# Row flags by matmul instead of GpSimd, the gate's exponential by GpSimd pow, and the gelu table asked for after the last exponential

## Chip, cores, metric

The kernel runs as one program on the 8 cores of one Trainium2 chip. Each core computes one batch row (256 tokens of 128 features) of the same network and no core speaks to another. The time is that of the slowest core, in device microseconds.

Engine names: PE is TensorE (matmuls), DVE VectorE, ACT ScalarE, POOL GpSimd, SP SyncE, which here only issues DMA transfers.

## What is computed

Four layers follow one another, on the stream `x` and a context stream `c`. In outline, cut to what matters:

```python
def _L0(x, c, tgt_mask, src_mask):         # decoder layer, both attentions masked
    score = where(mask == 0, -inf, q @ k.T / sqrt(8)); attn = softmax(score)
    sa = mha(x, x, tgt_mask); h = layernorm(x + sa)
    ca = mha(h, c, src_mask); h2 = layernorm(h + ca)
    return layernorm(h2 + relu(h2 @ f1) @ f2)
def _L1(x, c): ...                         # two attentions whose key counts come from the data, feed-forward
def _L2(x, c): ...                         # c: linear attention (encoder). x: linear attention on itself, then on c
def _L3(x, c):                             # two attentions, then a mixture of experts
    vals, idx = top_k(h @ rw.T + rb, 2); gates = softmax(vals)
    return x + sum_k gates[k] * (gelu(h @ fc1[idx_k] + b1) @ fc2[idx_k] + b2)
```

With 16 heads of 8 features, `softmax` of a row whose mask is all zero is not a number; the kernel must give NaN in those rows. The scores of masked places get -1e30, so the kernel marks fully masked rows by an extra factor, `row_nan`, which is 0 or NaN.

## The kernel before, in words

The program is a list of some 470 steps, each with a name and a kind. Steps of stream s0 carry `x`; steps of s1 are side work that s0 needs later: keys and values of the context, the whole encoder layer of the third layer, casts and stacks of keys. Names: `a0` to `a5` are the six attentions (a0, a1 in the first layer; a2, a3 in the second; a4, a5 in the last). Inside one, `m` are maxima of scores, `s` their split into two bfloat16 parts on POOL (`HL`), `n` the turn of these parts by PE into `MT`, `e` scores with the maximum subtracted and their exponential on ACT, `v` values, `r` the division. Heads 8 to 15 get their maxima into the stacked queries by a DMA, `SQ<-MT`. `le` is the encoder's linear attention: `lek`, `leq` make positive features (matmul, `LM` on DVE, exp on ACT, `LK` or `LQ` on DVE), `lekv` and `leo` the product and the output, `let` and `le` its output projection; `ffe` is its feed-forward, `n6` and `n7` its two normalisations (stats, then `centre`, which reads the matmul's bank). `ls` and `lc` are the decoder's two linear attentions, `d0` the turn of `X` between them.

A function `plan()` places the steps one by one at build time. It estimates how long each takes from the table `LASTS` (microseconds by engine), prefers the step with the longest work behind it, and treats a change between exp and gelu (`TABLE_OF`) as a cost. `follows` ties one step behind another. Every engine then runs its part of the list in that one order, so a number in the table decides where side work stands. PE's results of most steps go to two wide PSUM banks (`W`), used by turns: a step waits until the one before the last has been read. Ahead of a turn behind a normalisation, PE runs ten dummy matmuls (`SA<-max_pick,identb`, line 959) while it has nothing to do.

The places that the change touches. POOL's `mask_nan` (lines 1588 to 1599) compares both masks with zero, multiplies along the rows by halves in eight steps and makes `row_nan`, before its first `HL`. ACT's `logits` (1468 to 1472) is the exponential of the gate's difference `GD`. The gelu table is loaded by ACT when the first expert's gelu comes (1484). Weight rows `ROW` (1796 KB) are loaded by SP in the first attention (875).

Of the kernel before, what the change touches and what calls it, by code (L numbers as in the profile page):

```python
# [29 lines left out]
MASKED = -1e30  # L30
HUGE = 3e38

# [88 lines left out]
    "lin_out": [("PE", 0.8), ("DVE", 0.8)], "logits": [("PE", 0.3), ("DVE", 1.0), ("ACT", 0.3)],  # L121
# [61 lines left out]
def uses(kind, p):  # L183
# [43 lines left out]
    if kind == "mask_nan":  # L227
        return {"mask_nan": 1}, []
# [68 lines left out]
def program_steps():  # L297
# [21 lines left out]
    def attention(n, w, bias, mask, lengths, needs, rows=(), with_keys=()):  # L319
# [29 lines left out]
        for g in range(GROUPS + 4):  # L349
# [94 lines left out]
    add("mask_nan", "mn", ["x"], 1)  # L444
    add("masks", "masks", ["mb"], 1)
    follows["masks"] = "a0m0/3"
# [219 lines left out]
def build(nc, x, ctx, mask0, mask1, mats, expert_mats, cols, rows, fc2_bias, out):  # L666
# [8 lines left out]
    with ExitStack() as stack:  # L675
# [25 lines left out]
        minus_half = sb("minus_half", [128, TT])  # L701
        exp_loaded = sb("exp_loaded", [128, 1])
# [53 lines left out]
        mask_vis = EXPERT[:, 0, 0:2, :]  # L756
# [88 lines left out]
        with nc.Block() as block:  # L845
# [92 lines left out]
            def _(pe):  # L938
# [48 lines left out]
                def masks(st):  # L987
# [3 lines left out]
                    for m in range(2):  # L991
# [6 lines left out]
                        last.then_inc(wide_full, 1)  # L998

# [319 lines left out]
                kinds = {"turn": turn, "masks": masks, "key_rows": key_rows, "queries": queries, "keys": keys,  # L1319
# [12 lines left out]
            def _(act):  # L1332
# [135 lines left out]
                def logits(st):  # L1468
# [9 lines left out]
                def expert(st):  # L1478

                    if st.e < EXPERTS:  # L1480
                        for c in range(CHUNKS):
# [8 lines left out]
                         "lin_k": lin_k, "lin_q": lin_q, "logits": logits, "gates_turn": gates_turn,  # L1490
                         "expert": expert}
                for st in steps:
                    if st.kind in kinds:
                        kinds[st.kind](st)

            @block.gpsimd
            def _(pool):
# [58 lines left out]

                def affine(st):
# [30 lines left out]
                def mask_nan(st):  # L1588

                    pool.wait_ge(masks_loaded, 32)  # L1590
                    link(pool.tensor_scalar(mask_vis[:, :, :], mask_in[:, :, :], 0.0, None, ALU.is_equal))
                    for width in (128, 64, 32, 16, 8, 4, 2, 1):
                        vis = mask_vis[:, :, :].rearrange("p m (t k) -> p (m t) k", t=QT)
                        last = pool.tensor_tensor(vis[:, :, 0:width], vis[:, :, 0:width], vis[:, :, width:2 * width],
                                                  ALU.mult)
                        link(last)
                    nan = row_nan[:, :, :].rearrange("p m t -> p (m t)")
                    link(pool.tensor_scalar(nan, vis[:, :, 0], HUGE, None, ALU.mult))
                    pool.tensor_scalar(nan, nan, HUGE, 0.0, ALU.mult, ALU.mult).then_inc(sem["mask_nan"], 1)

                kinds = {"mask_nan": mask_nan, "stats": stats, "affine": affine, "prebias": prebias,
# [6 lines left out]
            def _(dve):  # L1608
# [21 lines left out]
                dve.memset(pairs(PQ[:, :, :, :].rearrange("p a o t -> p (a o) t")), 0.0).then_inc(picked_cleared, 1)  # L1630
                link(dve.memset(minus_half[:, :], -0.5))
# [43 lines left out]
                def masks(st):  # L1675

                    for m in range(2):
                        bank = wide(st.w + m)[:, :].bitcast(bf16)
                        dve.tensor_copy(mask_k[:, m, :, :].rearrange("p t k -> p (t k)"), bank[:, 0:QT * SEQ]) \
                           .then_inc(sem["mask_turned"], 1)  # L1680

# [451 lines left out]
```

## Time and profile before

| | us |
|---|---|
| median of 3 runs | 323.88 (323.01 to 324.9) |
| the profiled execution | 321.71 |
| its span, on core 1, the slowest | 319.9 |
| spans of the eight cores | 316.5 to 319.9 |
| outside the span (321.71 - 319.9) | 1.8 |
| PE busy | 257.6, 81% |
| DVE busy | 171.1, 53% |
| ACT busy | 123.6, 39% |
| POOL busy | 54.2, 17% |

The profile lists each instruction of one execution on the slowest core, with start and duration, the engine's idle time before it and what ended that idle time. PE's granted clock has two levels, shown as 1.00 (2.4 GHz) and 0.50 (1.2 GHz). PE is busy most of the time, but that share holds the dummy matmuls. What an edit is worth has to be read at its own place.

### The profile page before, as it was taken

Reading aid. Unit: us, or ns where it says so; the run is one execution under the profiler, and the core shown is the slowest. Engines: PE = TensorE matmul, PEld = TensorE weight load, DVE = VectorE, ACT = ScalarE, POOL = GpSimd, SP = SyncE. Lnnn points to the kernel's source line nnn. Section 1 sums busy time; section 2 is a strip of 40 time slices with the busy share of each in tenths; the row PEclk is TensorE's granted clock in tenths of the full one; section 3 lists DMA queues with packets and bytes.
Section 4 is the critical chain, followed back from the end, with each engine's and each line's share of the span. In section 5 each row is a group of like instructions: output and inputs, shape, how many; then the busy total and the mean of one; then the engine's idle time right before and its main releaser. Section 6 shows DMA issues by size and latency. Waiting matters only on the chain. (4 is left out here: it accounts for less than half of the span.)

```text
span 319.9 us, 5172 instructions; the slowest of 8 cores (316.5 to 319.9 us)
## 1 busy us (share of the span) xinstructions
PE 257.6 (81%) x1777; PEld 157.5 (49%) x1777; DVE 171.1 (53%) x585; ACT 123.6 (39%) x252; POOL 54.2 (17%) x133
## 2 busy tenths in 40 slices
PE   5759877798887997669988577968897699869996
PEld 2425444354454774345444345434443354347885
DVE  6577347963537955678475543346933583332111
ACT  4634632264324463215712112114571237154442
POOL 7860102110331102001024120120100010000000
PEclk9998999799997999787999997987999769999999
DMA  6169101400001400140000000001400100000000
GB/s 144 44 204 342 81 2 47 136 3 1 22 4 42 142 3 0 29 132 0 3 12 12 2 0 1 0 2 42 141 1 0 27 0 3 1 0 2 0 0 18
DMA packets 10209, 13.15 MB, mean 41 GB/s; under 512 B 1104, under 2 KB 7368, under 8 KB 10056
## 3 DMA queue, kind: packets, MB, share of 16 engines
q1 hardware_dynamic: 10040, 12.79, 13.4%
q8 instruction: 15, 0.25, 0.3%
q14 instruction: 10, 0.08, 0.1%
q10 hardware_dynamic: 144, 0.04, 0.1%
HBM read 10.27 MB, written 0.13 MB: 33 GB/s over the span
## 5 line engine op out<-in xcount | busy, mean ns | idle before, releaser
L1427 ACT ACTIVATE P<-ST 128x512 f32<-128x512 f32 (+1 forms) x96 | 52.3, 579 | 33.1 <-PE ST L1147 20.4
L959 PE MATMUL SA<-max_pick,identb 128*128 128x512 bf16 x154 | 39.3, 384 | 0.0
L1880 DVE TENSOR_REDUCE NEG<-SA 128x2 f32<-128x512 f32 x48 | 30.4, 683 | 5.6 <-PE SA L1101 5.6
L1101 PE MATMUL SA<-PK,PQ 128*128 128x256 bf16 (+1 forms) x96 | 19.0, 295 | 11.2 <-DVE NEG L1876 5.2
L1554 POOL TENSOR_TENSOR RS<-MV,minus_half 128x2 f32<-128x2 f32 x15 | 10.6, 705 | 101.0 <-DVE MV L1702 101.0
L1184 PE MATMUL W<-P,V 128*32 128x256 f32 (+1 forms) x384 | 24.9, 376 | 3.0 <-ACT P L1427 2.9
L1876 DVE CUSTOM_DVE_ANT_0 HB<-SA,mask_q 128x256 f32<-128x256 f32 x64 | 23.1, 420 | 4.7 <-PE SA L1101 4.3
L1885 DVE COPY OG<-W 128x256 f32<-128x256 f32 x24 | 10.2, 425 | 25.7 <-PE W L1184 25.7
L1584 POOL TENSOR_SCALAR HL<-NEG 128x8 bf16<-128x8 f32 x24 | 5.7, 236 | 101.8 <-DVE NEG L1880 58.3
L1306 PE MATMUL ST<-XT,EXPERT 128*128 128x256 f32 x64 | 19.5, 392 | 2.8 <-ACT HB L1484 2.0
L959 PEld LDWEIGHTS SA<-max_pick,identb 128*128 128x128 bf16 x154 | 15.3, 99 | 11.7
L1405 ACT ACTIVATE PQ<-W,ones_row 64x512 bf16<-64x512 f32 x20 | 13.6, 682 | 18.7 <-PE W L1045 18.5
L1484 ACT ACTIVATE HB<-ST,COL 128x256 f32<-128x256 f32 x32 | 15.0, 475 | 14.9 <-PE ST L1306 14.8
L1101 PE MATMUL SA<-SK,SQ 126*128 126x256 bf16 (+1 forms) x96 | 20.1, 314 | 0.0
L1129 PE MATMUL ST<-PQ,PK 128*128 128x256 bf16 x96 | 20.0, 288 | 0.0
L1312 PEld LDWEIGHTS W<-EXPERT,HB 128*128 128x128 f32 x128 | 18.8, 191 | 1.8 <-issue 0.3
L1312 PE MATMUL W<-EXPERT,HB 128*128 128x128 f32 x128 | 19.0, 275 | 0.2 <-issue 0.2
L2019 DVE SCALAR_TENSOR_TENSOR X<-W,G,X 128x128 f32<-128x128 f32 x16 | 4.9, 346 | 26.3 <-PE W L1312 26.3
L1433 ACT ACTIVATE MT<-W 128x256 bf16<-128x256 bf16 x24 | 8.8, 383 | 24.8 <-PE W L1158 16.5
L1147 PE MATMUL ST<-MT,max_pick 128*128 128x512 bf16 x40 | 17.0, 426 | 1.0 <-ACT MT L1433 0.8
L1101 PEld LDWEIGHTS SA<-PK,PQ 128*128 128x128 bf16 x96 | 7.8, 102 | 20.3 <-DVE NEG L1876 6.3
L1045 PE MATMUL W<-Q,select_q 128*128 128x256 bf16 x72 | 14.4, 347 | 3.3 <-issue 1.4
(253 smaller groups left out, 445.6 us busy)
## 6 DMA issues: line engine op xcount, KB each, us to landing
EXPERT<-in_expert_mats SPq DMA_DIRECT2D x8, 512.0 KB, 5.2
ROW<-in_rows SPq DMA_DIRECT2D x1, 1796.0 KB
SQ<-Q SPq DMA_DIRECT2D x36, 32.0 KB
MAT<-in_mats SPq DMA_DIRECT2D x2, 512.0 KB, 7.4
MAT<-in_mats SPq DMA_DIRECT2D x1, 768.0 KB, 13.0
MAT<-in_mats SPq DMA_DIRECT2D x1, 704.0 KB, 7.7
SK<-K SPq DMA_DIRECT2D x18, 32.0 KB
MAT<-in_mats SPq DMA_DIRECT2D x1, 516.0 KB, 12.4
```

The lines of the kernel that those rows point to most:

```text
L959: pe.matmul(SA[0][:, :], identb[:, :], max_pick[:, :, :].rearrange("p j c -> p (j c)"), start=True, stop=True)
L1045: last = pe.matmul(bank[:, i * T:(i + 1) * T], select[:, part, 2 * st.g + i, :], parts[:, part, :], start=(part == 0 and i == 0), stop=(pa ...
L1101: last = pe.matmul(bank[:, at:at + n_keys], query[:, qt * 128:(qt + 1) * 128], key[:, 0:n_keys], start=True, stop=st.mask != "causal", ski ...
L1129: last = pe.matmul(bank[:, at:at + n_q], key[:, kt * 128:(kt + 1) * 128], query[:, first:SEQ], start=(kt == 0 and st.mask not in (0, 1)), ...
L1147: last = pe.matmul(bank[:, :].rearrange("p (k q) -> p k q", k=QT), max_pick[:, j, :], MT[:, g, :].unsqueeze(1).to_broadcast([128, QT, SEQ] ...
L1184: last = pe.matmul(bank[32 * j:32 * j + 32, first:SEQ], v[:, kt, at:at + PV_ROWS], P[:, *probs(g, j, kt * SEQ, SEQ - first)], start=(kt == ...
L1306: pe.matmul(ST[n % EXP_BANKS][:, 0:T], EXPERT[:, 0, e, c * 128:(c + 1) * 128], XT[0][:, :], start=True, stop=True).then_inc(prob_full, 1)
L1312: last = pe.matmul(bank[:, t * 128:(t + 1) * 128], HB[0][:, (e - 1) % 2, d, t * 128:(t + 1) * 128], EXPERT[:, 1, e - 1, d * 128:(d + 1) * ...
L1427: act.activation(P[:, *probs(st.g, st.k, 0, used)], ST[n % EXP_BANKS][:, 0:used], ACT.Exp, scale=ATTN_SCALE).then_inc(sem["prob"], 1)
L1484: act.activation(HB[0][:, st.e % 2, c, :], ST[n % EXP_BANKS][:, 0:T], ACT.Gelu, bias=col("M_fb1", st.e * CHUNKS + c)).then_inc(sem["prob"], 1)
L1876: ins = dve.tensor_tensor_reduce(out=masked_scores[:, 2 * (n % 2) + qt, :], in0=tile[:, qt, :], in1=mask_q[:, st.mask, qt, :], scale=1.0, ...
L1880: ins = dve.tensor_reduce(dst, tile, AX.X, ALU.max)
```

## The change

`mask_nan` leaves POOL. Eight small matmuls of the turned mask with a column of ones sum it along the keys into a wide bank, and DVE compares the sum with the value that a fully masked row has. The step stands behind `a0e0/3` in `follows` and is placed behind `a0e1/3`; `a0r0` needs it. `a0ks0` now follows the mask's bits. The gate's exponential moves from ACT to POOL as e to the power `GD`, so `TABLE_OF` has no exponential behind the last attention, and ACT runs one gelu on a single column right behind the last exponential, which draws the table load there.

```diff
-    "lin_out": [("PE", 0.8), ("DVE", 0.8)], "logits": [("PE", 0.3), ("DVE", 1.0), ("ACT", 0.3)],
+    "lin_out": [("PE", 0.8), ("DVE", 0.8)], "logits": [("PE", 0.3), ("DVE", 1.0), ("POOL", 0.7)],
...
-    "mask_nan": [],
+    "mask_nan": [("PE", 0.5), ("DVE", 0.5)],
 }
-TABLE_OF = {"exps": "Exp", "lin_q": "Exp", "lin_k": "Exp", "logits": "Exp", "expert": "Gelu"}
+TABLE_OF = {"exps": "Exp", "lin_q": "Exp", "lin_k": "Exp", "expert": "Gelu"}
...
+                if (n, e) == ("a0", 0):
+                    needs.append("mn")
...
-    add("mask_nan", "mn", ["x"], 1)
+    follows["a0ks0"] = "mb"
     add("masks", "masks", ["mb"], 1)
+    add("mask_nan", "mn", ["masks"], 1)
+    follows["mn"] = "a0e0/3"
...
+                                last = pe.matmul(bank[:, at:at + 1], mask_k[:, m, kt, qt * 128:(qt + 1) * 128],
+                                                 ones[:, 0:1], start=(at + kt == 0), stop=(kt == QT - 1),
+                                                 skip_group_check=True)
+                    last.then_inc(wide_full, 1)
...
-                    act.wait_ge(sem["gate_diff"], st.end["gate_diff"])
-                    act.activation(GE[:, :], GD[:, :], ACT.Exp).then_inc(sem["gate_exp"], 1)
...
+                    if st.name == f"a5e{GROUPS - 1}/{GROUP - 1}":
+                        act.activation(exp_loaded[:, :], q_fill[:, :], ACT.Gelu)
...
+                    pool.wait_ge(sem["gate_diff"], st.end["gate_diff"])
+                    pool.tensor_tensor(GE[:, :], euler[:, :], GD[:, :], ALU.pow).then_inc(sem["gate_exp"], 1)
...
-                    link(pool.tensor_scalar(mask_vis[:, :, :], mask_in[:, :, :], 0.0, None, ALU.is_equal))
-                    for width in (128, 64, 32, 16, 8, 4, 2, 1):
...
+                    dve.tensor_scalar(nan, w[:, 0:2 * QT], ALL_MASKED, HUGE, ALU.is_le, ALU.mult) \
+                       .then_inc(sem["nan_read"], 1)
```

With the table's new numbers and needs, `plan()` lists the steps in another order from the start on. Much of stream s1 moves forward. Three places (line numbers of the changed kernel are some 20 higher).

The third attention's set-up on DVE. Before, from the keys' parts (`K`) to the count of keys that are not zero (`NZ`, `LEN`):

```order
L1799 TENSOR_TENSOR Q<-QR,Q 128x256
L1794 TENSOR_TENSOR KR<-W,K 128x256
L1797 CAST K<-KR 128x256
L1799 TENSOR_TENSOR K<-KR,K 128x256
L1829 TENSOR_SCALAR NZ<-W 16x256
L1836 TENSOR_REDUCE LEN<-NZ 16x1
```

and now:

```order
L1818 TENSOR_TENSOR Q<-QR,Q 128x256
L1813 TENSOR_TENSOR KR<-W,K 128x256
L1816 CAST K<-KR 128x256
L1818 TENSOR_TENSOR K<-KR,K 128x256
L1967 MEMSET LV 128x2
L1959 TENSOR_SCALAR LM<-W 128x256
L1961 SCALAR_TENSOR_TENSOR LK<-W,LM 128x256
L1848 TENSOR_SCALAR NZ<-W 16x256
```

The encoder's features `LM` and `LK`, and the memset of `LV`, all of step `lek`, have come in ahead of `NZ`.

The fourth attention's body on DVE. `NEG` are maxima, `OG` the first values. Before:

```order
L1961 TENSOR_SCALAR KVB<-block_sum,W 128x8
L1880 TENSOR_REDUCE NEG<-SA 128x2 x5
L1846 TENSOR_SCALAR len_nan<-W 128x16
L1847 TENSOR_SCALAR len_nan<-len_nan 128x16
L1880 TENSOR_REDUCE NEG<-SA 128x2 x7
L1885 COPY OG<-W 128x256
L1880 TENSOR_REDUCE NEG<-SA 128x2
```

and now:

```order
L1801 TENSOR_SCALAR V<-V,M 128x16x8 x2
L1899 TENSOR_REDUCE NEG<-SA 128x2 x12
L1717 BN_STATS BN<-W 128x6 x2
L1721 BN_AGGR MV<-BN 128x2 x2
L1741 SCALAR_TENSOR_TENSOR R<-W,MV,ROW 128x128 x2
L1865 TENSOR_SCALAR len_nan<-W 128x16
L1866 TENSOR_SCALAR len_nan<-len_nan 128x16
L1810 SCALAR_TENSOR_TENSOR KR<-W,COL,K3S 128x256
L1816 CAST K3S<-KR 128x256
```

Statistics and centre of the encoder's first normalisation (`BN`, `MV`, `R<-W`), and the last layer's key parts (`KR`, `K3S`), have come in between the maxima; on PE the second turn of `HL` now stands behind a step that takes the bank which `R<-W` reads.

The decoder's second linear attention on PE, from its queries (`W<-XT,MAT`) over the encoder's feed-forward (`W<-MAT,HB`), stacks of keys (`W<-K3S`), values (`W<-MAT,KT`), the turn of the encoder's result `CC`, its features (`W<-MAT,ET`) and `W<-LV,LK` to the output `W<-KVB,LQ`. Before:

```order
L1240 MATMUL W<-XT,MAT 128x256
L1225 MATMUL W<-MAT,HB 128x128 x4
L1045 MATMUL W<-K3S,select_k 128x256 x6
L1193 MATMUL W<-MAT,KT 128x128 x2
L1045 MATMUL W<-K3S,select_k 128x256 x6
L984 MATMUL W<-identf,CC 128x128 x2
L1193 MATMUL W<-MAT,ET 128x128 x4
L1250 MATMUL W<-LV,LK 128x129 x2
L959 MATMUL SA<-max_pick,identb 128x512 x2
L1260 MATMUL W<-KVB,LQ 128x136 x2
```

and now:

```order
L1261 MATMUL W<-XT,MAT 128x256
L992 MATMUL W<-identf,CC 128x128 x2
L1214 MATMUL W<-MAT,ET 128x128 x4
L1271 MATMUL W<-LV,LK 128x129 x2
L967 MATMUL SA<-max_pick,identb 128x512 x2
L1281 MATMUL W<-KVB,LQ 128x136 x2
```

The feed-forward, both stacks and the values no longer stand between queries and output; they stand some steps earlier.

## Rows read from the trace of the kernel before

**Rows 1.** the page, busy time by engine, and the chain's shares by engine

```profile
PE 257.6 (81%) x1777; PEld 157.5 (49%) x1777; DVE 171.1 (53%) x585; ACT 123.6 (39%) x252; POOL 54.2 (17%) x133
PE 20%; issue 9%; DVE 6%; ACT 2%; POOL 1%; POOLq 0%; DVEq 0%
```

**Rows 2.** timeline of POOL at the start: start us, us, engine, line, operation, operands, count

```profile
13.36 2.80 POOL L1591 TENSOR_SCALAR EXPERT<-HB 128x1024 f32<-128x1024 int32 x1
16.24 4.19 POOL L1594 TENSOR_TENSOR EXPERT<-EXPERT 128x512 f32<-128x512 f32 x8
...
21.11 0.24 POOL L1584 TENSOR_SCALAR HL<-NEG 128x8 bf16<-128x8 f32 x1
```

**Rows 3.** timeline of PE in the first attention, bracket: idle before, and its releaser

```profile
21.70 0.28 PE L1158 MATMUL W<-identb,HL 128*128 128x128 bf16 x2 [1.81 <-POOL HL L1585]
...
34.18 0.39 PE L1129 MATMUL ST<-SQ,SK 128*128 128x256 bf16 x2 [1.05 <-DMA SQ<-MT]
```

**Rows 4.** timeline of SP: the issue of SQ<-MT, first attention and third

```profile
28.78 5.22 SPq L918 DMA_DIRECT2D SQ<-MT  x2
...
112.02 0.70 SPq L918 DMA_DIRECT2D SQ<-MT  x1
```

**Rows 5.** timeline of PE between first and second attention: the ten dummy matmuls

```profile
46.99 2.32 PE L959 MATMUL SA<-max_pick,identb 128*128 128x512 bf16 x10
```

**Rows 6.** timeline of DVE: third attention's set-up, and the feature map elsewhere

```profile
99.17 0.41 DVE L1829 TENSOR_SCALAR NZ<-W 16x256 f32<-16x256 f32 x1
...
101.52 0.69 DVE L1858 CAST PK<-W 128x512 bf16<-128x512 f32 x1 [0.82 <-PE W L1051]
...
174.65 0.42 DVE L1940 TENSOR_SCALAR LM<-W 128x256 f32<-128x256 f32 x1 [1.45 <-PE W L1193]
...
175.55 0.42 DVE L1942 SCALAR_TENSOR_TENSOR LK<-W,LM 128x256 f32<-128x256 f32 x1 [0.48 <-ACT LM L1456]
```

**Rows 7.** timeline of DVE and PE: fourth attention's body; statistics and centre elsewhere

```profile
149.19 1.35 DVE L1880 TENSOR_REDUCE NEG<-SA 128x2 f32<-128x512 f32 x2 [0.31 <-PE SA L1101]
...
149.64 0.39 PE L1158 MATMUL W<-identb,HL 128*128 128x128 bf16 x4
...
150.55 0.39 PE L1147 MATMUL ST<-MT,max_pick 128*128 128x512 bf16 x1 [0.30 <-ACT MT L1433]
...
171.67 0.49 DVE L1698 BATCH_NORM_STATS2 BN<-W 128x6 f32<-128x128 f32 x2
...
172.58 0.61 DVE L1722 SCALAR_TENSOR_TENSOR R<-W,MV,ROW 128x128 f32<-128x128 f32 x2 [0.19 <-DVE MV L1702]
```

**Rows 8.** timeline of PE and DVE: second decoder linear attention and the turn before

```profile
184.63 2.32 PE L959 MATMUL SA<-max_pick,identb 128*128 128x512 bf16 x10
186.79 0.38 PE L984 MATMUL W<-identf,X 128*128 128x128 f32 x2
...
194.23 1.13 PE L1193 MATMUL W<-MAT,ET 128*128 128x128 f32 x8 [0.56 <-ACT ET L1368]
...
199.95 0.17 DVE L1969 TENSOR_SCALAR LZ<-W 128x16 f32<-128x16 f32 x1 [1.47 <-PE W L1260]
```

**Rows 9.** windows of all engines: span, busy and count each, PE clock, DMA share, GB/s

```profile
196.70:200.10 3.40, 3.32 (x12) 2.26 (x12) 0.62 (x4) 0.00 (x0) 0.00 (x0) 0.50 0.01 2
```

**Rows 10.** timeline of all engines: end of the last attention to the first expert

```profile
276.51 0.47 ACT L1438 ACTIVATE XT<-W,COL 128x256 f32<-128x256 f32 x1 [3.14 <-PE W L1202]
...
279.14 0.72 POOL L1554 TENSOR_TENSOR RS<-MV,minus_half 128x2 f32<-128x2 f32 x1 [11.57 <-DVE MV L1702]
...
282.00 1.54 PE L1306 MATMUL ST<-XT,EXPERT 128*128 128x256 f32 x6
...
283.08 1.28 ACT L1484 ACT_TABLE_LOAD   x1
...
284.38 1.74 ACT L1484 ACTIVATE HB<-ST,COL 128x256 f32<-128x256 f32 x4
...
290.00 0.61 DVE L2019 SCALAR_TENSOR_TENSOR X<-W,G,X 128x128 f32<-128x128 f32 x2 [4.97 <-PE W L1312]
```

More of the change, by code:

```diff
@@ L10 @@
 from contextlib import ExitStack
+import math
 import numpy as np
@@ L30 @@
 MASKED = -1e30
+ALL_MASKED = 255.5 * float(np.array([np.array([MASKED], np.float32).view(np.uint32)[0] + 0x8000 & 0xFFFF0000], np.uint32)
+                           .view(np.float32)[0])
 HUGE = 3e38
+EULER = math.e
 TWO_ONES = float(np.array([0x3F803F80], np.uint32).view(np.float32)[0])
@@ L227, in uses @@
     if kind == "mask_nan":
-        return {"mask_nan": 1}, []
+        return {"nan_read": 1, "mask_nan": 1}, [("nan_read", 1)]
     if kind == "masks":
@@ L701, in build @@
         minus_half = sb("minus_half", [128, TT])
+        euler = sb("euler", [128, TT])
         exp_loaded = sb("exp_loaded", [128, 1])
@@ L998, in masks, with mask_nan @@
                         last.then_inc(wide_full, 1)
+                def mask_nan(st):
+                    pe.wait_ge(sem["mask_turned"], by["masks"].end["mask_turned"])
+                    bank = wide(st.w)
+                    for m in range(2):
+                        for qt in range(QT):
+                            at = m * QT + qt
+                            for kt in range(QT):
+                                last = pe.matmul(bank[:, at:at + 1], mask_k[:, m, kt, qt * 128:(qt + 1) * 128],
+                                                 ones[:, 0:1], start=(at + kt == 0), stop=(kt == QT - 1),
+                                                 skip_group_check=True)
+                    last.then_inc(wide_full, 1)
                 def key_rows(st):
@@ L1317, in expert @@
                         last.then_inc(wide_full, 1)
-                kinds = {"turn": turn, "masks": masks, "key_rows": key_rows, "queries": queries, "keys": keys,
+                kinds = {"turn": turn, "masks": masks, "mask_nan": mask_nan, "key_rows": key_rows, "queries": queries, "keys": keys,
                          "vals": vals, "stack": stack, "lengths": lengths, "no_keys": no_keys, "maxima": maxima, "negatives": negatives, "exps": exps,
@@ L1587, in _ @@
                 pool.wait_ge(dve_consts, 100)
-                def mask_nan(st):
-                    pool.wait_ge(masks_loaded, 32)
-                    link(pool.tensor_scalar(mask_vis[:, :, :], mask_in[:, :, :], 0.0, None, ALU.is_equal))
-                    for width in (128, 64, 32, 16, 8, 4, 2, 1):
[L1593 to L1601, printed above, removed]
+                kinds = {"stats": stats, "affine": affine, "prebias": prebias, "logits": logits,
                          "neg_split": neg_split}
@@ L1680, in masks, with mask_nan @@
                            .then_inc(sem["mask_turned"], 1)
+                def mask_nan(st):
+                    w = wide(st.w)
+                    nan = row_nan[:, :, :].rearrange("p m t -> p (m t)")
+                    dve.tensor_scalar(nan, w[:, 0:2 * QT], ALL_MASKED, HUGE, ALU.is_le, ALU.mult) \
+                       .then_inc(sem["nan_read"], 1)
+                    dve.wait_ge(sem["nan_read"], st.end["nan_read"])
+                    dve.tensor_scalar(nan, nan, HUGE, 0.0, ALU.mult, ALU.mult).then_inc(sem["mask_nan"], 1)
                 def double(st):
@@ L2021, in expert @@
                     ins.then_inc(sem["expert_mixed"], 1)
-                kinds = {"mask_bits": mask_bits, "masks": masks, "double": double, "stats": stats, "normalise": normalise, "centre": centre,
+                kinds = {"mask_bits": mask_bits, "mask_nan": mask_nan, "masks": masks, "double": double, "stats": stats, "normalise": normalise, "centre": centre,
                          "blend": blend, "mask_bias": mask_bias, "rowmask": rowmask, "nonzero": nonzero,
```

6 lines of the change are left out of this document (3 added, 3 removed).

## Prediction

> **What bounds the kernel now.** I read the busy times first, then the chain of work that ended last, then the timeline at each place where the change moves something. PE is busy for 81% of the span, but the chain gives PE's own work only 20% beside 9% of issue and 6% of DVE [rows 1]: the kernel is a chain of short hand-offs between PE, DVE, ACT and POOL. POOL at 17% is no bound by itself. It matters where a single step of it is late, and there is one such place, at the start. So each part below is costed at its own hand-off, and the parts are added: the steps of `x` follow one another, so a delay in one is passed on unless the next waits for something else that is later still.
>
> **The flags of masked rows.** POOL compares for 2.80 us and multiplies for 4.19 us, and its first `HL` starts only at 21.11 [rows 2]. PE then waits 1.81 us for it, turning `HL` at 21.70 [rows 3]. Without the tree the turn comes 1.8 us earlier. Then the gain meets the next wait. The first scores that use the stacked queries (34.18) come after 1.05 us of waiting for the transfer `SQ<-MT` [rows 3]. SP issues it at 28.78 and spends 5.22 us on two issues, while the third attention's one issue takes 0.70 us [rows 4]. The difference is what else is in flight: the load of `ROW`, 1796 KB, was issued ahead of it. If the transfer lands when `ROW`'s packets are through, an earlier turn only makes PE wait longer there: gain 0. If it lands a fixed time behind its issue, the gain is 1.8. I take 0, since PE already waits for it, with the issue stretched, and keep -1.8 for the range. The added work is eight matmuls one column wide and two DVE operations on 128x4; the nearest row for such a small operation is 0.17 us, writing `LZ` [rows 8], so some 0.4 us on DVE and, for PE, less than the 1.13 us of eight matmuls 128 wide [rows 8]. They stand in the same stretch in front of that wait and cost 0 as long as it is there, up to +0.5 if it is gone.
>
> **Between the first and the second attention.** The context's turn leaves this place, so PE comes earlier to the ten dummy matmuls, which run 46.99 to 49.31 [rows 5] while the normalised rows are there before they end. By what was in front of them, one turn and its hand-over, I put this at -0.45 (an estimate; between 0 and -0.6).
>
> **The third attention's set-up.** `lek` moves in ahead of `NZ`. DVE's path over `LM`, ACT's exp and `LK` takes from 174.65 to 175.55 + 0.42 = 175.97, 1.32 us [rows 6], and all of it now stands in front of `NZ` at 99.17, for which the key count waits, and with it the first maxima. PE has eight more matmuls there, 1.13 us [rows 8]. If PE's part lies beside DVE's work the cost is 1.3; if all adds up it is 1.32 + 1.13 = 2.4. I take +1.8, the middle, since the bank wait ties the two together in part. This is no mere shift: where `lek` stood before it lay beside DVE work on the way to the next layer.
>
> **Four small hand-offs.** In the turns before the second and third layers' steps and the two feed-forwards, a side step now stands between the normalised rows and PE's turn: a blend or feature operation of 0.42 us, or a cast of 0.69 [rows 6]. At one operation each this is 0.4 + 0.45 + 0.7 + 0.45 = +2.0 (0 if each hides behind the dummy matmuls, +2.8 at 0.69 each).
>
> **The fourth attention.** Its set-up loses `lekv` and a hop over ACT: -0.9 by two operations of 0.42. In its body DVE now makes `n6`'s statistics and centre behind the 14th maximum, and the second turn of `HL` on PE needs the bank that the centre reads. The maximum ends at 149.19 + 1.35 = 150.54; statistics to the end of the centre take 171.67 to 173.19, 1.52 us; so the turn, at 149.64 before, comes at 152.06, or 151.15 with the 0.9. Behind it stand the key matmuls that now come between its two halves, and then the first `ST<-MT` (150.55 before) comes at some 152.95 [rows 7]. What waits behind the turn on PE is the whole second group of exponentials. I take +2.5 net. It is +1 if the maxima move earlier by more than I assume, and +3.4 if the 0.9 is not gained.
>
> **The decoder's linear attentions.** Here the side chain was late. After `d0` at 186.79, PE did the encoder's feed-forward, two stacks and the values before it came to `CC`'s features at 194.23, and `LZ`, the end, came at 199.95 [rows 8]. In the new order the features follow the queries and one turn. With `d0` 0.4 later (before, it stood behind dummy matmuls that ran from 184.63 [rows 8], which hide what moves ahead of it), the features come at about 190.2. From there to `LZ` the chain takes 199.95 - 194.23 = 5.72, so `LZ` comes at 195.9: -4.05. Of that chain, the stretch from 196.7 to 200.1 ran at a clock of 0.50 [rows 9]; at the full clock it would be a further us shorter, -5.1. I take -4.6, the middle.
>
> **The experts.** The table load, 283.08 to 284.36, stands between PE's first scores, which start at 282.00, and the first gelu at 284.38 [rows 10]. Behind the last exponential ACT is idle for 3.14 us, up to 276.51 [rows 10], which hides the 1.28 us and the small gelu. Then the gelu waits only for PE's first scores, ready at about 282.63: -1.7 (at least -1.3, the load alone). The row shows the gelu 0.02 us behind the end of the load. The Trainium skill, in "ScalarE: Activation LUTs", section "What ACT_TABLE_LOAD costs", counts a drain of about 1.38 us beside a load of 1.28; by that the sum would be some 1 us lower, but no drain shows behind the load in this row. The pow on POOL takes 0.72 us [rows 10], against an exp on ACT of some 0.2; the gate is needed at 290.00 [rows 10], over 4 us after it is ready, so the half us more is hidden by the first expert's matmuls. Were that cover gone, it would cost +0.5.
>
> **Sum.** 0 - 0.45 + 1.8 + 2.0 + 2.5 - 4.6 - 1.7 = -0.45. Against the profiled execution that is 321.71 - 0.45 = 321.3. The median of the runs, 323.88, lies 2.2 above that execution, so I forecast 323.88 - 0.45 = 323.4: **no change that can be told**. About 0.5%, 1.6 us, is what a measurement of this kernel can tell from no change.
>
> **Rivals.**
> Faster. The `SQ<-MT` transfer lands with its issue and the first 1.8 are kept, and the fourth attention's turn costs only +1: -0.45 - 1.8 - 1.5 = -3.75, 320.1. For it: on the cores that do not wait for that transfer, nothing else stands behind POOL. Against it: the slowest core does wait, and a slower neighbour sets the time. Chance 0.30.
> Slower. PE stands idle longer in front of `SQ<-MT` and in front of the second turn in the fourth attention. After stretches in which PE had little to do, this trace shows the clock at 0.50, as from 196.7 to 200.1, where PE was busy 3.32 of 3.40 us [rows 9]. Such a stretch costs up to half its busy time, 1.66 us. Two new ones give -0.45 + 3.3 = +2.85, 326.7; one gives 325.1, still inside what can't be told. It decides from the point where the new idle time is as long as that ahead of the stretches that are there. For it: two waits of 2 to 3 us. Against it: dummy and real matmuls on either side. Chance 0.27. The Trainium skill, in "TensorE: Matmul & The Clock Gate", section "The HAM clock gate", says that the clock goes to 1.2 GHz when the engine has been idle and comes back with sustained work, which speaks against any new wait on PE; the row agrees as to the level.
> The change does not do what it says: the load stays in front of the first gelu, or the gate comes late. Then -1.7 is lost: +1.25, 325.1, inside no change.
>
> **How the numbers follow.** No change, 323.4, has 0.43, and its own range, from the ends of the terms that are likeliest to move, is 321.9 to 325.5. Faster has 0.30, slower 0.27. The range for 8 in 10 reaches to both rivals' times but not past them: 320.0 to 326.8.
>
> **What would show it.** Right: PE's first `HL` turn near 19.9 and the first `ST<-SQ,SK` still near 34; `NZ` later against the first maxima by 1.3 to 2.4; a wait of PE for DVE's centre ahead of the fourth attention's second turn, 2 us long; `LZ` about 4.6 earlier behind `d0`; no table load between the gate and the first gelu. Wrong: `ST<-SQ,SK` well ahead of 33, or stretches at 0.50 behind the new waits, or a turn in the fourth attention that waits for maxima and not for the centre.

## The result

| | us (median) | ratio to the kernel before |
|---|---|---|
| the kernel before, 4 runs | 323.82 (323.01 to 324.9) | 1 |
| the changed kernel, 4 runs | 330.9 (328.07 to 332.28) | 1.0204, interval 1.0107 to 1.0301 |

The changed kernel is slower by some 7 us, where 0.45 us faster was forecast and the range ended at 326.8. Ratios here and below are of fast executions alone, while the medians hold every execution, also those few in which the cores of one die show a lower clock and the time is some per cent longer. Each ratio is to executions of the kernel before made beside it.

The two kernels run the same steps of `x` in the same order, so the starts of the exponentials (96 in the six attentions) and of the first gelu cut both traces into the same stretches. Their lengths, each the mean of the eight cores, say where the time went:

| stretch | before, us | after, us | change | forecast |
|---|---|---|---|---|
| start to the first exponential | 23.29 | 20.34 | -2.95 | |
| first attention, to its third group | 10.79 | 14.58 | +3.79 | |
| first attention, third and fourth group | 5.53 | 7.14 | +1.61 | |
| *the three together* | | | *+2.45* | *0* |
| first to second attention | 21.04 | 20.56 | -0.48 | -0.45 |
| second attention | 15.06 | 14.98 | -0.08 | 0 |
| second to third attention | 31.36 | 33.10 | +1.74 | 0.4 + 1.8 = +2.2 |
| third attention | 12.18 | 12.15 | -0.03 | 0 |
| third to fourth attention | 25.20 | 28.65 | +3.45 | 0.45 - 0.9 = -0.45 |
| fourth attention | 13.42 | 19.27 | +5.85 | 2.5 + 0.9 = +3.4 |
| fourth to fifth attention | 66.93 | 64.27 | -2.66 | 0.7 + 0.45 - 4.6 = -3.45 |
| fifth attention to the end of the sixth | 45.63 | 45.22 | -0.41 | 0 |
| to the first gelu | 11.60 | 9.95 | -1.65 | -1.7 |
| the experts | 35.50 | 35.51 | +0.01 | 0 |
| all | 317.53 | 325.72 | +8.19 | -0.45 |

Three stretches miss: the first attention by 2.45, the way from the third to the fourth attention by 3.9, and the fourth attention by 2.45. This is one execution of each kernel; the runs below show that the first of the three is partly a difference between executions.

### The profile page after: what moved, and what is told of

Same layout as the page of the kernel before. It is cut to its first block, busy times and chain, and to the rows that moved or that the text cites. A ratio compares the mean times of both kernels' runs of the same rounds, so it can differ in the third digit from the quotient of the medians.

```text
span 328.2 us, 5182 instructions; the slowest of 8 cores (322.8 to 328.2 us)
## 1 busy us (share of the span) xinstructions
PE 258.2 (79%) x1785; PEld 157.7 (48%) x1785; DVE 169.8 (52%) x588; ACT 124.4 (38%) x252; POOL 48.8 (15%) x123
## 4 chain that ended last, share of the span: by engine, by line
PE 51%; DVE 20%; issue 15%; ACT 6%; DMA 4%; POOL 2%; DVEq 0%; SPq 0%; POOLq 0%
PE SA L967 6%; DVE NEG L1899 6%; PE W L1205 5%; PE W L1066 5%; PE W L1333 4%; PE ST L1327 4%; PE ST L1150 3%; DVE HB L1895 3%; PE W L1214 3%; DMA SQ<-MT 3%; PE SA L1122 3%; ACT XT L1386 2%; PE W L992 1%; PE W L1246 1%; PE W L1034 1%
## 5 line engine op out<-in xcount | busy, mean ns | idle before, releaser
L967 PE MATMUL SA<-max_pick,identb 128*128 128x512 bf16 x154 | 42.7, 409 | 0.0
L1205 PE MATMUL W<-P,V 128*32 128x256 f32 (+1 forms) x384 | 25.7, 387 | 3.0 <-ACT P L1448 2.9
L967 PEld LDWEIGHTS SA<-max_pick,identb 128*128 128x128 bf16 x154 | 16.1, 105 | 13.3 <-issue 2.7
L1150 PE MATMUL ST<-SQ,SK 128*128 128x256 bf16 x96 | 16.5, 274 | 6.4 <-DMA SQ<-MT 6.4
L1150 PE MATMUL ST<-PQ,PK 128*128 128x256 bf16 x96 | 19.3, 280 | 0.0
L1122 PE MATMUL SA<-SK,SQ 126*128 126x256 bf16 (+1 forms) x96 | 17.9, 278 | 0.2
L1205 PEld LDWEIGHTS W<-P,V 128*32 128x32 f32 x384 | 10.3, 111 | 13.4 <-ACT P L1448 6.9
L1386 ACT ACTIVATE XT<-W,COL 128x256 f32<-128x256 f32 x9 | 5.1, 564 | 30.6 <-PE W L992 30.6
```

The costliest lines, as they stand in the source:

```text
L967: pe.matmul(SA[0][:, :], identb[:, :], max_pick[:, :, :].rearrange("p j c -> p (j c)"), start=True, stop=True)
L1122: last = pe.matmul(bank[:, at:at + n_keys], query[:, qt * 128:(qt + 1) * 128], key[:, 0:n_keys], start=True, stop=st.mask != "causal", ski ...
L1150: last = pe.matmul(bank[:, at:at + n_q], key[:, kt * 128:(kt + 1) * 128], query[:, first:SEQ], start=(kt == 0 and st.mask not in (0, 1)), ...
L1205: last = pe.matmul(bank[32 * j:32 * j + 32, first:SEQ], v[:, kt, at:at + PV_ROWS], P[:, *probs(g, j, kt * SEQ, SEQ - first)], start=(kt == ...
```

## The profile after

The page of the slowest core (core 4, span 328.2 us) has nearly the same busy times, POOL's excepted. Its chain is followed back over nearly the whole span, and PE has half of it. The shares of the chain in [rows 1] add up to 38% only: there the chain was followed back no further than 191.61 us, and of that part PE's 20 in 38 are half as well. So the two chains can't be compared share by share, and that PE's own work is a fifth of the kernel, as the prediction reads it, does not follow from that line. In the changed kernel's chain DMA has 4%, of which `SQ<-MT` is 3%.

```profile
PE 258.2 (79%) x1785; PEld 157.7 (48%) x1785; DVE 169.8 (52%) x588; ACT 124.4 (38%) x252; POOL 48.8 (15%) x123
...
PE 51%; DVE 20%; issue 15%; ACT 6%; DMA 4%; POOL 2%; DVEq 0%; SPq 0%; POOLq 0%
```

All further rows are of core 1, as those of before are. **The first attention.** Timeline of PE and SP, and one window of all engines (span, busy and count of PE, PEld, DVE, ACT and POOL, clock, DMA share, GB/s):

```profile
18.34 0.28 PE L1179 MATMUL W<-identb,HL 128*128 128x128 bf16 x2
...
28.89 0.34 PE L1016 MATMUL W<-ones,mask_k 128*128 128x1 bf16 x8
...
33.08 0.61 PE L1150 MATMUL ST<-SQ,SK 128*128 128x256 bf16 x2 [3.01 <-DMA SQ<-MT]
...
34.47 1.94 PE L1205 MATMUL W<-P,V 128*32 128x256 f32 x16
...
17.94 0.49 SPq L883 DMA_DIRECT2D ROW<-in_rows  x1
...
25.41 5.53 SPq L926 DMA_DIRECT2D SQ<-MT  x2
```

```profile
32.90:36.30 3.40, 3.22 (x21) 1.18 (x21) 0.00 (x0) 1.19 (x2) 0.72 (x1) 0.50 0.02 7
```

The first turn of `HL` has no wait for POOL any more and comes at 18.34 (21.70 [rows 3]). `SQ<-MT` is issued at 25.41 (28.78 [rows 4]), but the scores that need it start at 33.08, hardly earlier than 34.18 [rows 3], after 3.01 us in which PE had nothing to do. On core 0 that wait is 5.97 us; the mean of the cores is 4.4, against 0.4 before. Behind it the clock is 0.50 for the 3.4 us of the window, and 16 matmuls of the values take 1.94 us, where 16 took 0.86 to 1.07 us at the full clock. Not every core shows this: on core 3, behind a wait of 3.09 us, the clock stayed at 1.00 and the third and fourth group took 5.53 us, as before. The flags' own matmuls take 0.34 us and lie in front of the wait.

**The third attention's set-up.** Timeline of DVE:

```profile
100.81 0.42 DVE L1961 SCALAR_TENSOR_TENSOR LK<-W,LM 128x256 f32<-128x256 f32 x1 [0.48 <-ACT LM L1477]
101.15 0.40 DVE L1848 TENSOR_SCALAR NZ<-W 16x256 f32<-16x256 f32 x1
```

`NZ` stands behind `LK`, as the order said (99.17 before, [rows 6]).

**From the third to the fourth attention.** Timeline of PE before, where the ten dummy matmuls start at 124.66 and the turn `y1` at 126.82:

```profile
124.66 2.32 PE L959 MATMUL SA<-max_pick,identb 128*128 128x512 bf16 x10
126.82 0.38 PE L984 MATMUL W<-identf,R 128*128 128x128 f32 x2
```

and of PE and DVE after:

```profile
125.43 0.60 PE L1261 MATMUL W<-ET,MAT 128*128 128x256 f32 x2
129.04 1.23 PE L1271 MATMUL W<-LV,LK 128*128 128x129 f32 x4 [3.01 <-DVE LQ L1961]
130.06 3.21 PE L967 MATMUL SA<-max_pick,identb 128*128 128x512 bf16 x10
133.11 0.38 PE L992 MATMUL W<-identf,R 128*128 128x128 f32 x2
...
128.56 0.42 DVE L1961 SCALAR_TENSOR_TENSOR LQ<-W,LM 128x256 f32<-128x256 f32 x1 [0.48 <-ACT LM L1477]
130.30 0.29 DVE L1978 TENSOR_TENSOR KVB<-W,block_mask 128x128 f32<-128x128 f32 x1 [1.32 <-PE W L1271]
...
130.65 0.59 DVE L1730 TENSOR_SCALAR R<-R,MV,RS 128x128 f32<-128x128 f32 x2
```

PE makes the encoder's queries (`W<-ET,MAT`) and then waits 3.01 us for DVE's `LQ` before `lekv` (`W<-LV,LK`). Only behind that come the ten dummy matmuls. They take 3.21 us, where ten took 2.32 before: the clock is 0.51 from 128.4 to 131.9. Core 1 is the mildest case; on the mean of the cores the dummies take 4.2 us. Only behind those comes the turn `y1`, at 133.11, though DVE had normalised its rows by 131.24. DVE's normalisation itself (130.65) stands behind `KVB`, which waits for `lekv`. On the mean of the cores `y1` comes 10.95 us behind the last exponential of the third attention, 6.56 before: 4.39 later. From `y1` to the fourth attention it takes 17.70 us, 18.65 before: 0.95 less.

**The fourth attention.** Timeline of PE before, without a wait at the scores with `SQ,SK`:

```profile
154.47 0.60 PE L1129 MATMUL ST<-SQ,SK 128*128 128x256 bf16 x4
```

and of PE, DVE, ACT and SP after, with a window:

```profile
156.82 0.27 PE L1179 MATMUL W<-identb,HL 128*128 128x128 bf16 x2 [2.59 <-DVE R L1741]
...
157.62 0.67 PE L1044 MATMUL W<-KT,MAT 128*128 128x256 f32 x2 [0.50 <-ACT MT L1454]
158.12 0.27 PE L1179 MATMUL W<-identb,HL 128*128 128x128 bf16 x2
...
164.86 0.60 PE L1150 MATMUL ST<-SQ,SK 128*128 128x256 bf16 x4 [2.18 <-DMA SQ<-MT]
...
156.07 0.61 DVE L1741 SCALAR_TENSOR_TENSOR R<-W,MV,ROW 128x128 f32<-128x128 f32 x2 [0.21 <-DVE MV L1721]
...
158.74 0.38 ACT L1454 ACTIVATE MT<-W 128x256 bf16<-128x256 bf16 x1
...
158.93 3.98 SPq L859 DMA_DIRECT2D SK<-K3S  x6
162.96 1.34 SPq L926 DMA_DIRECT2D SQ<-MT  x2
```

```profile
165.90:169.40 3.50, 3.50 (x26) 1.75 (x22) 1.19 (x5) 2.29 (x5) 0.00 (x0) 0.51 0.02 5
```

Two waits of PE. The first is the forecast one: the second turn of `HL` waits 2.59 us for the centre (`R<-W`). The second is new: the scores with `SQ,SK` wait 2.18 us for `SQ<-MT`. SP issued six transfers `SK<-K3S` for `a5k` (158.93 to 162.91) and the first `SQ<-MT` only behind them, at 162.96, though PE had turned its parts at 158.12 and ACT had copied them by 159.12. On the mean of the cores this second wait is 0.94 us. Behind it, too, the clock is low: 0.51 in the window.

**The linear attention and the experts.** Timeline of PE, DVE, ACT and POOL:

```profile
200.95 0.38 PE L992 MATMUL W<-identf,X 128*128 128x128 f32 x2
...
209.42 0.17 DVE L1988 TENSOR_SCALAR LZ<-W 128x16 f32<-128x16 f32 x1 [1.47 <-PE W L1281]
...
280.94 1.28 ACT L1511 ACT_TABLE_LOAD   x1
282.23 0.20 ACT L1511 ACTIVATE exp_loaded<-q_fill 128x1 f32<-128x1 f32 x1
...
290.28 1.77 ACT L1499 ACTIVATE HB<-ST,COL 128x256 f32<-128x256 f32 x4 [1.24 <-PE ST L1327]
...
290.46 0.69 POOL L1577 TENSOR_TENSOR GE<-euler,GD 128x2 f32<-128x2 f32 x1 [3.05 <-DVE GD L2004]
```

From `d0` (`W<-identf,X`) to `LZ` it takes 209.42 - 200.95 = 8.47 us, against 199.95 - 186.79 = 13.16 [rows 8]: 4.7 less. The table load stands behind the last exponential, 8 us ahead of the first gelu, which waits for nothing but PE's scores. A gelu on one column starts 0.01 us behind the load's end; the Trainium skill, in "ScalarE: Activation LUTs", section "What ACT_TABLE_LOAD costs", counts a drain of about 1.38 us beside the load, and here, as in [rows 10], none shows between the load and what follows it.

## Experiments

Several of them fix the order of the steps. For that the planner's choice of the next step is replaced by a list of names, and nothing else of it is touched:

```diff
-        kind, name, s, p, needs = min(ready, key=lambda c: (
-            starts[c[1]] - URGENCY * (left[c[1]] - LAG * c[2]) - AHEAD.get(c[0], 0)))
+        kind, name, s, p, needs = next(e for e in unplaced if e[1] == ORDER[len(steps)])
```

The theory at first was that the edits are harmless and the new order of the side steps is what costs. The rival was that the edits themselves cost, through the first attention's wait.

### The edits without the new order

`both_old_order` is the changed kernel with the list of the kernel before, `mn` placed as the change places it:

```diff
-ORDER: ... a0e1/2 a0e1/3 a0r0 ...            (mn on POOL, at the start)
+ORDER: ... a0e1/2 a0e1/3 mn a0r0 ...
```

> All edits of the changed kernel, with the steps placed in the order of the kernel before; only the flag step stands where the change puts it. Theory A (the new order of the side steps is what costs; the edits alone give the 1.7 us of the table load and lose at most the 2.4 us by which the first attention ended later): 322 to 325 us, a ratio of 0.995 to 1.003 to the kernel before. Rival B (the edits themselves cost, through the first attention's longer wait for SQ<-MT and what follows it): 328 us or more, ratio 1.013 or more.

Measured: 322.69 us, ratio 0.9984 (0.9954 to 1.0015). The way to the first gelu is 9.95 us, as in the changed kernel; third to fourth attention takes 25.46 and the fourth 13.56, as before. So what the changed kernel loses between the second attention and the end of the fourth, 11.0 us in all, and the 2.7 that it wins behind that, belong to the order. But the wait for `SQ<-MT` in the first attention is there (3.1 us, mean of the cores), and that attention ends 1.4 us later than before.

`tail_old_order` is the kernel before with the tail alone:

```diff
-                    act.activation(GE[:, :], GD[:, :], ACT.Exp).then_inc(sem["gate_exp"], 1)
+                    pool.tensor_tensor(GE[:, :], euler[:, :], GD[:, :], ALU.pow).then_inc(sem["gate_exp"], 1)
...
+                    if st.name == f"a5e{GROUPS - 1}/{GROUP - 1}":
+                        act.activation(exp_loaded[:, :], q_fill[:, :], ACT.Gelu)
```

> The kernel before, order and POOL flags included, with only the gate's exponential on POOL and the gelu asked for behind the last exponential. Theory A: the first gelu comes 1.7 us earlier and the end with it: 322.2 us, ratio 0.995. Rival B (the pow on POOL or the load in its new place takes the gain back): ratio 1.000, and the profile shows the experts waiting for the gate or the last attention waiting for ACT.

Measured: 321.91 us, ratio 0.9956 (0.9925 to 0.9988), the way to the first gelu 9.95 us: theory A. The flags add nothing to this: with them it is 0.9984, some 0.9 us more, with intervals that overlap. Here nothing was changed at the start, yet the first attention ended 1.9 us later than in the profile of before (mean wait for `SQ<-MT` 1.6 us in place of 0.4). So 2 us at that place are within what one execution differs from the next, and the 2.45 of the first attention in the table can't all be put down to the change: the profile of before caught a short wait.

### Third to fourth attention

```diff
-ORDER: ... z0 n3s leq lekv n3 y1 nz a3q m1 f3 a3x a3ql leo ...
+ORDER: ... z0 n3s leq n3 y1 nz a3q m1 f3 a3x a3ql lekv leo ...
```

> The changed kernel with one step of the encoder's linear attention, lekv (W<-LV,LK), moved from in front of the turn y1 to five steps behind it. Theory A (lekv waits for DVE's features and the ten dummy matmuls ahead of y1 stand behind that wait, so that y1 came about 3.3 us late): y1's turn comes about 3 us earlier against the end of the third attention, the time falls by 2 to 3 us from the changed kernel's 330.9, ratio to before 1.012 to 1.016. Rival B (y1 is late because of the normalisation that stands behind the features on DVE): y1 within 0.5 us of where it was, ratio 1.02.

Measured: 326.7 us, ratio 1.0108 (1.0066 to 1.015). Timeline of PE:

```profile
124.65 0.60 PE L1290 MATMUL W<-ET,MAT 128*128 128x256 f32 x2
125.08 2.32 PE L996 MATMUL SA<-max_pick,identb 128*128 128x512 bf16 x10
128.61 0.49 PE L1021 MATMUL W<-identf,R 128*128 128x128 f32 x2 [1.21 <-DVE R L1759]
```

The dummies follow the queries at once and are through at 127.40; the turn now waits 1.21 us for the rows, and for no dummy. From the last exponential of the third attention to `y1` it takes 6.17 us (mean of the cores), against 10.95 in the changed kernel and 6.56 before. Some of it is lost behind `y1`, where `lekv` now stands: the whole way is 26.13 against 28.65, 2.5 less. Theory A by the place of `y1`. The ratio lies 1.0204 - 1.0108 = 0.96%, 3.1 us, under the changed kernel's, somewhat more than expected; the two intervals overlap at their ends.

The second run on this place leaves the order and takes the dummies away:

```diff
-                    if st.kind == "turn" and st.after[0] == "load":
+                    if st.kind == "turn" and st.after[0] == "load" or st.name == "y1":
                         return
```

> The changed kernel without the ten dummy matmuls ahead of the turn y1, every step in its place. Theory A1 (the dummies behind the wait of lekv delay the turn): y1's turn comes about 1.9 us earlier, when the normalised rows are there, and about half of the 3.3 us of delay goes; the time falls by 1 to 2 us, unless PE's clock is low for longer behind it. Theory A2 (the delay is the normalisation on DVE, which stands behind lekv's KVB): y1 within 0.4 us of where it was, ratio 1.02.

Timeline of PE:

```profile
130.59 1.23 PE L1271 MATMUL W<-LV,LK 128*128 128x129 f32 x4 [3.01 <-DVE LQ L1961]
132.69 0.66 PE L992 MATMUL W<-identf,R 128*128 128x128 f32 x2 [0.87 <-DVE R L1730]
```

The turn starts 2.10 us behind `lekv` in place of 4.07, and waits 0.87 us for the rows. On the mean of the cores it comes 7.92 us behind the last exponential in place of 10.95, 3.0 earlier, where A1 had 1.9. Of this 1.3 us are lost again behind `y1`: from there to the fourth attention it takes 18.97 us in place of 17.70, at a mean clock of 0.69 in place of 0.83, the proviso of A1. So the way is 26.89 us, 1.76 less than in the changed kernel, half of the 3.45. What `y1` is still late against before, 7.92 - 6.56 = 1.36 us, goes with `lekv` itself, as the run before shows, since its wait stands ahead of the turn on PE and its `KVB` ahead of the normalisation on DVE. Both theories hold in part. The ratio to before, 1.0177 (1.0099 to 1.0254), median 329.87 us, is 0.9 us under the changed kernel's, which the intervals don't tell apart.

### The fourth attention

```diff
-ORDER: ... a3s1 n6s n6 a3n1 a3z a3s2 a5k a3n2 ... z1 n4s n4 a5ks0 a5w f4 y2 ...
+ORDER: ... a3s1 n6s n6 a3n1 a3z a3s2 a3n2 ... z1 n4s n4 a5k a5ks0 a5w f4 y2 ...
```

> The changed kernel with the last layer's key step a5k, its stack a5ks0 and its values a5w moved from the middle of the fourth attention to behind that attention's last normalisation. Theory A (its six transfers SK<-K3S stand on SP ahead of SQ<-MT, for which the scores of the third group waited 2.2 us, and its work on DVE delays two maxima): the wait of ST<-SQ,SK in the fourth attention falls under 0.3 us, that attention is 2.5 to 4 us shorter, ratio to before 1.010 to 1.015 after about 1 us is lost at the turn y2. Rival B (the wait for SQ<-MT is only the later turn of the maxima): the wait stays at about 2 us, ratio 1.02.

Measured: 332.22 us, ratio 1.0293 (1.0242 to 1.0343): slower, which neither theory had. Timeline of PE:

```profile
163.91 0.60 PE L1179 MATMUL ST<-SQ,SK 128*128 128x256 bf16 x4
...
176.77 0.61 PE L1095 MATMUL W<-K3S,select_k 128*128 128x256 bf16 x2 [3.11 <-DVE K3S L1845]
...
178.97 2.92 PE L996 MATMUL SA<-max_pick,identb 128*128 128x512 bf16 x10
181.73 0.38 PE L1021 MATMUL W<-identf,R 128*128 128x128 f32 x2
```

The scores with `SQ,SK` (163.91) have no wait at all: the transfers of `a5k` were what `SQ<-MT` stood behind. The fourth attention takes 17.61 us in place of 19.27. But the stack of keys in its new place waits 3.11 us for DVE's second part of the keys, the dummies come behind it, slowed (2.92; the clock is 0.79 from 178.9 to 182.0), and `y2` behind them: 12.58 us behind the last exponential on the mean of the cores, in place of 6.98. The way from the fourth to the fifth attention grew from 64.27 to 68.79. It is the fault of `y1` once more, and this run made it. So the steps went behind `y2`:

```diff
-ORDER: ... z1 n4s n4 a5k a5ks0 a5w f4 y2 ff1u f6 p1 ff1 n5s ...
+ORDER: ... z1 n4s n4 f4 y2 a5k ff1u f6 p1 ff1 a5ks0 a5w n5s ...
```

> The changed kernel with a5k moved to behind the turn y2, its stack and values a5ks0 and a5w to behind the feed-forward's second product. With them between the fourth attention and y2 the way from that attention to the fifth had grown from 64.3 to 68.8 us. Theory A (the stack waits for key parts from DVE, and the ten dummy matmuls and y2 stand behind that wait): the way comes back to 64 to 66 us while the fourth attention still has no wait for SQ<-MT; 325 to 328 us. Rival B (the key step itself, wherever it stands, costs 4 us there): 68 us or more again, 330 us.

```profile
164.44 0.60 PE L1179 MATMUL ST<-SQ,SK 128*128 128x256 bf16 x4
...
172.17 2.32 PE L996 MATMUL SA<-max_pick,identb 128*128 128x512 bf16 x10
175.84 0.49 PE L1021 MATMUL W<-identf,R 128*128 128x128 f32 x2 [1.35 <-DVE R L1759]
```

The dummies are through at 174.49 and the turn waits for its rows alone. The way is 65.19 us, with `y2` 6.21 us behind the last exponential, and the fourth attention 17.62: theory A by the waits and the way. But the two stretches together, 82.81 us, are only 0.7 less than the changed kernel's 83.54. The time, 329.72 us, ratio 1.021 (1.0174 to 1.0246), misses the 325 to 328 expected and is not told apart from the changed kernel's; 3.7 us of wait for `SQ<-MT` at the start are in it (mean of the cores).

```diff
-ORDER: ... a3m0/2 let le a3m0/3 ... a3s1 n6s n6 a3n1 ... y2 ff1u f6 ...
+ORDER: ... a3m0/2 a3m0/3 ... a3s1 a3n1 ... y2 let le ff1u n6s n6 f6 ...
```

> The changed kernel with the encoder's output projection (let, le) and first normalisation (n6s, n6) moved from the fourth attention to behind the turn y2. Theory A (the second turn of HL waits for the centre n6, 2.6 us in the changed kernel): that wait goes, the first ST<-MT behind it follows the turn within 1.5 us, the fourth attention is 2 to 4 us shorter and the time falls by 1 to 3 us, ratio 1.011 to 1.017, the rest being lost where the steps now stand. Rival B (the turn waits for the maxima, which are late anyway): the wait stays over 1.5 us, ratio 1.02.

Measured: 330.99 us, ratio 1.0273 (1.021 to 1.0336). Timeline of PE:

```profile
154.83 0.28 PE L1208 MATMUL W<-identb,HL 128*128 128x128 bf16 x2
...
163.03 0.60 PE L1179 MATMUL ST<-SQ,SK 128*128 128x256 bf16 x4 [2.17 <-DMA SQ<-MT]
```

The second turn (154.83) has no wait, and from the first group's exponentials to the second's it takes 5.90 us in place of 8.44 (4.83 before). So the centre's wait is 2.5 of the 5.85. It gives back nothing over all: the wait for `SQ<-MT` (2.17) stays, 2.1 us in place of 0.9 as the mean of the cores, the attention takes 17.81, and the way to the fifth grows by 1.8 to 66.05, so that the two together are 83.86 us, against 83.54. The wait fell as theory A has it, the time didn't. No run takes both waits away at once.

### The first attention

What PE waits for is a transfer of 4 KB on SP's queue, issued behind 1796 KB of `ROW`. The next kernels issue `ROW` and `FC2B` behind both `SQ<-MT`:

```diff
-                    sp.dma_start(ROW[:, :], rows.partition_broadcast(128)).then_inc(rows_loaded, 16)
-                    sp.dma_start(FC2B[:, :], fc2_bias).then_inc(rows_loaded, 16)
...
+                    if st.name == "a0n3":
+                        load_rows(st)
```

> The edits in the order of the kernel before, with SP issuing the load of ROW and FC2B behind the second SQ<-MT of the first attention and no longer ahead of both. Theory A (the 1.8 us that POOL gives back at the start are lost because SQ<-MT lands only when ROW's packets are through): ST<-SQ,SK follows its turn at about 31, without a wait over 1 us, the first attention ends 2 to 4 us earlier than in the same kernel with the early load, 319 to 321 us, ratio to before 0.985 to 0.992. Rival B (the wait is for the weight matrices issued before ROW, or the rows then come too late for the first bias): within 1 us of the same kernel with the early load, 322 to 324 us.

> The kernel before, flags on POOL and gate's exponential on ACT, with only the load of ROW and FC2B issued behind the second SQ<-MT. Theory A: its wait of about 1 us at ST<-SQ,SK goes, ratio 0.995 to 1.000; the distance to the kernel with the edits and the late load is then what the flags and the tail are worth together, 1.8 + 1.7 = 3.5 us. Rival B (flags on POOL cost nothing even with the queue free): the distance is 1.7 us, that of the tail alone.

> The changed kernel, its own order, with the load of ROW and FC2B issued behind the second SQ<-MT. Theory A (its first attention ended 2.4 us late because PE waited for SQ<-MT behind ROW, up to 6 us on one core, and then ran at 1.2 GHz): no wait over 1 us at ST<-SQ,SK, no clock of 0.50 between 30 and 42 us, the first attention ends about 5 us earlier than in the changed kernel, some 325 to 327 us, ratio 1.007 to 1.013; what is left over the kernel before is the cost of the new order behind it. Rival B (the first attention has no part in the loss): 329 us or more.

| kernel | `ROW` early | `ROW` late |
|---|---|---|
| before | 1 | 0.9916 (0.9885 to 0.9948), 319.46 us |
| the edits, order of before | 0.9984 (0.9954 to 1.0015) | 0.9800 (0.9763 to 0.9836), 315.72 us |
| the changed kernel | 1.0204 (1.0107 to 1.0301) | 1.0019 (0.9993 to 1.0045), 323.08 us |

Timeline of SP, PE and POOL in `rows_behind`, and a window:

```profile
26.17 5.54 SPq L958 DMA_DIRECT2D SQ<-MT  x2
31.75 0.46 SPq L915 DMA_DIRECT2D ROW<-in_rows  x1
...
30.66 0.38 PE L1184 MATMUL ST<-SQ,SK 128*128 128x256 bf16 x2
...
40.22 0.72 POOL L1631 TENSOR_TENSOR X<-X,ROW 128x256 f32<-128x256 f32 x1 [10.26 <-DMA FC2B<-in_fc_bias]
```

```profile
30.00:34.00 4.00, 3.93 (x38) 2.24 (x38) 1.89 (x11) 2.86 (x6) 0.00 (x0) 1.00 0.00 1
```

The scores follow the last turn without a wait (30.66), the clock stays at 1.00, and the first bias (`X<-X,ROW`) waits for the load until 40.22, which costs nothing here: the way to the second attention takes 21.14 us, 21.04 before. On the mean of the cores the first attention ends 3.2 us earlier than before. Theory A in all three, and each gain is larger than expected: 0.9800 against 0.985 to 0.992, 0.9916 against 0.995 to 1.000, 1.0019 against 1.007 to 1.013. The changed kernel gets back 6.0 us (1.0204 - 1.0019 = 1.85%) by this one move. What it still has over `rows_behind`, 2.2%, some 7 us, is the new order, and with the early load it is the same: 1.0204 - 0.9984 = 2.2%. So the wait in the first attention is not what makes the changed kernel slower than the same edits in the old order; it is where the gain of the flags is lost. With the queue free, the edits are worth 0.9916 - 0.9800 = 1.16%, 3.7 us: 1.65 of the tail, and the rest, some 2.1, of the flags. With the early load nothing of the flags' part shows: 0.9984 against 0.9956 for the tail alone.

`rows_behind`, 315.72 us, is the best version: 2% under the kernel before and 4% under the changed one.

## Why the prediction was wrong

In short: the order was forecast at +1.25 us (-0.45 + 1.8 + 2.0 + 2.5 - 4.6) and cost some 7; the edits were forecast at 0 - 1.7 and gave some 0.5 (0.9984), not told from nothing. The step that failed is the price of the moved side steps, each as one operation on PE or DVE: `y1`'s hand-off, 0.45, measured 4.39, and the fourth attention, +3.4 without the gain of its set-up, measured 5.85. A smaller miss, in size not settled, is the first attention's "gain 0".

**The table load: right.** -1.7 forecast, -1.65 measured, and the tail alone gave it.

**The gate on POOL: right.** The pow ends at 291.15, the gates made from it are ready at 292.94, and PE first reads them at 295.74. The margin is 2.8 us, where the prediction had over 4.

**First to second attention: right.** -0.45 and -0.48.

**Second to third attention: right in mechanism and nearly in size,** 2.2 and 1.74.

**The decoder's linear attentions: right in mechanism.** `LZ` was to come 4.6 earlier with `d0` 0.4 later, -5.0 from `d0` on; -4.7 was measured on core 1. With the hand-offs around it, the stretch came to -2.66 and not -3.45.

**The first attention: the step "gain 0" failed on the other side.** That the transfer lands with `ROW`'s packets and not with its issue was right, and the late load shows it. That a longer wait "only makes PE wait longer" was wrong: idle PE came back at 0.50 of its clock, and on seven of the eight cores the third and fourth group took longer than before. The Trainium skill, in "TensorE: Matmul & The Clock Gate", section "The HAM clock gate", ties the low clock to idle time; the window at 32.90 agrees, while core 3 kept the full clock behind a wait as long. So the length of the new idle time alone did not decide it, as the prediction had it; and the row from which it took the level (196.7) followed 6.7 us in which PE was busy for 3.41 of them, at a clock of 1.00, so not an idle PE. The prediction had the low clock as the rival, with 1.66 us for such a stretch. The third and fourth group took 1.61 longer on the mean, but 0 to 2.6 on single cores, so that the means agree so closely is luck. The rival had a chance of 0.27, held down by the argument that matmuls stand on either side. They stand behind the wait, where they don't prevent it.

How much of the 2.45 is the change is not settled: the runs with the tail alone and with both edits differ by 0.28%, 0.9 us, and don't tell it from 0. The start, too, moved by more than was forecast: the first exponential came 2.95 us earlier, 2.7 in the old order, and not 1.8. And one argument for "gain 0" was a misreading. The 5.22 us for two issues [rows 4] are one issue at 28.78 and one at 33.36, of some 0.66 us each, for two turns; in `rows_behind`, with no `ROW` ahead, the same two span 5.54. No issue was stretched by what was in flight.

**Third to fourth attention: the step "at one operation each" failed.** `y1` was priced as a DVE operation of 0.45 ahead of the normalisation, "0 if each hides behind the dummy matmuls". It came 4.39 late. The dummies don't hide the step: they stand behind it on PE and start when its wait ends. The other term of this stretch, -0.9 for the set-up behind `y1`, was right: -0.95. The step moved ahead of `y1` was not only `leq`'s operations but `lekv`, a matmul that waits for DVE, then ACT, then DVE. `lekv_behind_y1` brought `y1` to 6.17 us and got back 2.5 of the 3.45; taking away the dummies alone gave 1.76.

**The fourth attention: the step "+2.5" was right for the wait it named and incomplete.** The wait for the centre was 2.59 us on core 1, and moving it away took 2.5. The six transfers of `a5k` were left out, though `a5k` was named as the step between the two turns: SP issues them ahead of `SQ<-MT`. Without them its wait was nil and the attention 1.7 shorter. The sum of the step went by PE and DVE; SP's queue was not followed. Moving either step out of the attention, though, won next to nothing in time, as it cost as much elsewhere.

**The range** ended at two stretches of low clock. In the profiles three errors of one sign, each some 2.5 to 4 us, had no place in it, as each moved step was priced as a single operation.

## What to carry to other kernels

- A step that is moved ahead of a row of dummy matmuls takes them with it: they run behind the moved step's wait. Look at what the moved step waits for, not how long it is.
- Follow each moved step on the queue that issues its transfers. Here a transfer of 4 KB behind a load of 1796 KB came in with the load. Where a wait ends at a transfer, move the load before making anything earlier.
- To tell an edit from the reordering that a planner makes of it, freeze the order first.

## What was not expected of the hardware

With `ROW` issued first, the scores that need `SQ<-MT` came 15 to 16 us behind the issue of `ROW` (14 to 16.5 on single cores), whether `SQ<-MT` was issued early or late: before, `ROW` at 18.51 and the scores at 33.65, `SQ<-MT` issued at 29.00; after, 18.65 and 34.30, `SQ<-MT` issued at 25.22 (means of the eight cores). From the issue of the 4 KB to the scores it took 4.7 us in the one and 9.1 in the other. Before, the transfer need not have taken all of that, as three cores had no wait for it; after, all eight waited. With `ROW` behind it, the issue at 25.90 was followed by the scores at 30.42, 4.5 us, with no wait on any core.

Left open: why the first attention's wait differs by 2 us between executions of kernels with the same start; why the clock fell behind that wait on some cores and not on core 3; and how the 1.7 us beyond the two waits in the fourth attention divide between the low clock and the maxima that `a5k` holds up on DVE.
